# A transformer block with latent attention and experts on eight cores: scalar squared norm, four row groups, long-row loads, a new order

## What was changed

Six parts, in one edit:

- The squared norm of the residual after `mobius_add` is no longer computed from its mean and variance but from the scalars of the addition (rows 5, 6, 7 and 15 of `sf1`: the clamped denominator, two new sums and the squared hyperbolic tangent). The statistics' chain (`prep`) waits for these scalars (`sb`) at its start, and for the mean and variance (`ba1`) only at its step `g1`.
- The latent maxima have a semaphore of their own (`lats`): the local steps of the second attention wait for the local rows (4 transfers), and only the step that holds the latent scores waits for the latent rows (2).
- The latent scores of the first pass are issued as one step over both halves of the heads, with four row groups in turn, where it was two steps with two row groups each.
- The weights are laid out on the host so that each partition's data is one long row, several small ones are joined (`misc`, `wob`, `gate`, `w12`, `Bc`), and the number of transfers falls.
- `ORDER` is new on every engine.
- `KEEP` is new: other steps, other counts (94 before, 91 after).

```diff
 ORDER = {
     "PE": [
-        "AAKKnqqqqRnqhqhqaaqaaaaaaaaaaDooWWWWohhoWWWWWaaWWaaaaaaaaRaaRooNRFFooppppppmmmmmmmNmFFkkkkkkkkkwpwwpwpwp",
-        "ppwmmmmwmmmemeekkkeeekeekkkkekwwwwweweeweeeeeeeeeeeeeeeeeeeeeeeee",
+        "KAAKnqqqqRnqhqhqaaqaaaaaaaaaaDooWWWWohhoRaaWWWWaaaaaaaaWaaWWooNRRFFooppppppmmmmNmmFFmkkkkkkkkpkwwwwwpwpp",
+        "ppwmmemmemmemkkeeekeekeekkkkekwwwwweweeeweeeeeeeeeeeeeeeeeeeee",
...
 KEEP = {
-    ('a', 0, 0): 4, ('lc', 0, 1, 1): 3, ('a', 1, 0): 2, ('pol', 0, 0): 6, ('pol', 0, 1): 1, ('mT', 0): 6,
-    ('qk', 0, 0): 4, ('qk', 1, 0): 1, ('h0', 0): 38, ('nmT', 0): 4, ('warm', 0): 11, ('warm', 1): 4, ('ob', 1): 5,
-    ('Q', 0): 3, ('po', 0, 1): 2,
+    ('a', 0, 0): 5, ('b', 0, 0): 2, ('lc', 0, 1, 0): 5, ('lc', 1, 0, 0): 4, ('pol', 0, 0): 3, ('mT', 0): 7,
+    ('h0', 0): 35, ('nmL', 1): 5, ('warm', 0): 5, ('ob', 1): 1, ('lc', 0, 0, 0): 1, ('bias', 'v'): 2, ('rowsB',): 6,
+    ('mT2', 1): 2, ('warm', 1): 1, ('oo', 1): 7,
 }
...
-                for h in two:
-                    yield
-                    ps = take(pair, ("l", b, h), dve_max.at(b, f"lh{h}"))
-                    for t in range(2):
+                yield
+                ps = [take(pair, ("l", b, h), dve_max.at(b, f"lh{h}")) for h in two]
+                for t in range(2):
+                    for h in two:
                         for i, j, r, o in tiles(h):
                             m = 56 - 32 * t - 8 * j
-                            mm(ps[o, i, 0:256].rearrange("p (e t n) -> p e t n", e=2, t=2)[:, :, t, :], unit(r),
+                            mm(ps[h][o, i, 0:256].rearrange("p (e t n) -> p e t n", e=2, t=2)[:, :, t, :], unit(r),
                                ML[r, m:m + 64].unsqueeze(1).broadcast_to([32, 2, 64]), t == 0, False)
-                    for ee in range(2):
-                        for t in range(2):
+                for ee in range(2):
+                    for t in range(2):
+                        for h in two:
                             for i, r in groups(h):
-                                last = mm(ps[:, i, 128 * ee + 64 * t:128 * ee + 64 * t + 64],
+                                last = mm(ps[h][:, i, 128 * ee + 64 * t:128 * ee + 64 * t + 64],
                                           qk[r, ee, 512 + 128 * t:640 + 128 * t], qk[r, ee, 1280:1344], False, True)
-                    last.then_inc(*pe_max.mark(b, f"lh{h}"))
+                            if ee and t:
+                                last.then_inc(*pe_max.mark(b, f"lh{h}"))
...
-                    w.wait_ge(*rows[b % 2].at(b // 2))
+                    w.wait_ge(*(lats if v == 1 else rows)[b % 2].at(b // 2))
...
                 if late_x:
-                    w.wait_ge(*dve_fin.at(late_x[-1], "ba1"))
+                    w.wait_ge(*dve_fin.at(late_x[-1], "sb"))
...
-                yield from chain(s, u, PREP[:10], stt(a, mean, 256.0, mean, ALU.mult, ALU.mult), stt(ss, var, 256.0, a, ALU.mult, ALU.add),
+                if late_x:
+                    square = (tt(sf1[:, 6, :], sf1[:, 6, :], sf1[:, 15, :], ALU.mult),
+                              tt(ss, sf1[:, 6, :], sf1[:, 7, :], ALU.mult))
+                else:
+                    square = stt(a, mean, 256.0, mean, ALU.mult, ALU.mult), stt(ss, var, 256.0, a, ALU.mult, ALU.add)
+                yield from chain(s, u, PREP[:10], *square,
...
+                yield
+                if late_x:
+                    w.wait_ge(*dve_fin.at(late_x[-1], "ba1"))
+                yield from chain(s, u, ("g1", "g2"), tt(a, a, var, ALU.mult), ts(z, a, 1e-6, None, ALU.add))
...
-                          by(tt(cb, psi, xm, ALU.mult)), by(ts(t2, t2, 1.0, EPS, ALU.add, ALU.max)),
-                          recip(t1, t2), stt(ca, Aa, 1.0, t1, ALU.add, ALU.mult), by(tt(cb, cb, t1, ALU.mult)))
+                          by(tt(cb, psi, xm, ALU.mult)), by(ts(row(5), t2, 1.0, EPS, ALU.add, ALU.max)),
+                          recip(t1, row(5)), stt(ca, Aa, 1.0, t1, ALU.add, ALU.mult), by(tt(cb, cb, t1, ALU.mult)))
+                    if not half:
+                        yield
+                        yield from chain(s, b, ("sa", "sb"), tt(row(6), Aa, x2, ALU.add),
+                                         by(stt(row(7), t2, 1.0, t1, ALU.add, ALU.mult)))
...
                 for h in range(2):
-                    load(e, f"w1T{h}", wx[h][:, :, 0:256], chunks("w1T")[:, 4 * h:4 * h + 4])
-                    load(e, f"w2{h}", wx[h][:, :, 256:512], chunks("w2")[:, 4 * h:4 * h + 4])
-                load(e, "wo", wo[:, :, :], chunks("w_o"))
-                load(e, "bo", bo[:, :], A["b_o"].partition_broadcast(128))
-                load(e, "b1c", b1c, A["b1c"])
-                load(e, "brow1", brow[1], A["brow1"])
+                    load(e, f"w12{h}", WX[h], A[f"w12{h}"])
+                load(e, "wo", wob[:, :], A["wob"])
                 load(e, "wada1", wada[1], A["wada1"].rearrange("p (c n) -> p c n", c=2))
...
```

More of the change, by code:

```diff
@@ L35 @@
     "PE": [
-        "AAKKnqqqqRnqhqhqaaqaaaaaaaaaaDooWWWWohhoWWWWWaaWWaaaaaaaaRaaRooNRFFooppppppmmmmmmmNmFFkkkkkkkkkwpwwpwpwp",
-        "ppwmmmmwmmmemeekkkeeekeekkkkekwwwwweweeweeeeeeeeeeeeeeeeeeeeeeeee",
+        "KAAKnqqqqRnqhqhqaaqaaaaaaaaaaDooWWWWohhoRaaWWWWaaaaaaaaWaaWWooNRRFFooppppppmmmmNmmFFmkkkkkkkkpkwwwwwpwpp",
+        "ppwmmemmemmemkkeeekeekeekkkkekwwwwweweeeweeeeeeeeeeeeeeeeeeeeee",
     ],
     "DVE": [
[L40 to L44, removed]
+        "DssssssssPPPPPPPPPPPPPPPPPPPPPPPPPPPPPPPPPPPPPPPPPPPnnDnnnnnnnqqqqqqqqqnqnqqqnqnnqqnqnnhhnhqqqhGBqqqBqqq",
+        "qqqqqqGqqoooohhhoooooo1oDooooooooffffffhfffffffffffffDffffBffffPPfPPPPPPPfPPPPPPPPPfPffPPPPPPPPPPPPPPfPP",
+        "PPPPPPPPNNoooooNNooooNooNoNoooNoNoFFFDFFFFFFFFDFFFFooggggDgggggfggDgggfgggggggggggffgfgfffffffffffffffff",
+        "fffffpPPfPPPPfPPPfPfPPPPfPPPPPPPPDPDPfPPPPPPPPPPPPPpPPmPPPPmNNmmNNNNmNNmNmFFmFpFFFFFFFFFFFFBgggggggggggg",
+        "gggggggggggggggpwwwwwwwwwwwmpmmmmmmeeeeeepeeeeeeeeemeeeeeeeeeeewwwwwwwwwweweeeeeeeeeeeeeeeeeeeeeeeeeeeee",
+        "ee",
     ],
     "ACT": [
-        "PAAnnKnnnAKqqAqnqnnnnRhqhqaaaaqqaaaaaaoooWhhfffffWffWaaWWaaPaaaaaRNNaRNNooNRoggffggffgggfpffppPpppNNNNNk",
-        "kkggkggkgkkkggkppwppppweeeeekkkeeekekkkkkweweeeeeeeeeeee",
+        "PAAnnAKKnnnAqqqnqnnnnRhhqqaaaaqqaaaaaaoooWhhfffRfaafWffaaaPaaaaWNNaWWNNooNRRoggggffffgggpffpfppPppNNNNNk",
+        "kggkggkgkggkkkpkwpwppppeeeeeeekekkekkkekkkweweeeeeeeeeee",
     ],
     "POOL": [
-        "nnnnMGDfGNNgfNNgeeeeeeeeeeeeeeee",
+        "nnnnDGGMfNNgfNNgeeeeeeeeeeeeeeee",
     ],
     "SP": [
-        "****w*wmm*mmee",
+        "w***mmw*mmee",
     ],
@@ L175, in program @@
         bqkv = sb("bqkv", [128, 768])
-        wo = sb("wo", [128, 2, D])
-        bo = sb("bo", [128, D])
+        wob = sb("wob", [128, 3 * D])
+        wo, bo = wob[:, 0:512].rearrange("p (c n) -> p c n", c=2), wob[:, 512:768]
+        misc = sb("misc", [128, 1598])
+        two_of = lambda o, n: misc[:, o:o + 2 * n].rearrange("p (c n) -> p c n", c=2)
+        wgkv, wout, wrt = two_of(0, 256), two_of(512, 256), two_of(1024, 20)
+        b2, wr, ltm, sidx, bg = (misc[:, o:o + n] for o, n in ((1064, 256), (1320, 256), (1576, 16), (1592, 2), (1594, 4)))
         WG = sb("WG", [128, 2, 512])
@@ L289, in program @@
         two = (0, 1)
-        LOADS = ["cond", "idh", "wada0", "wada1", "brow0", "brow1", "b1c", "w1T0", "w1T1", "w20", "w21", "wqkv",
-                 "wo", "bo", "mf", "wat0", "wat1", "sidx", "gate0", "gate1", "w2c",
-                 *[f"B{r}" for r in range(6)], "wgkv", "ltm", "b2", "wr", "wout", "wrt", "bg", "WiT", "WoT"]
+        LOADS = ["cond", "idh", "wada0", "wada1", "brow0", "brow1", "w120", "w121", "wqkv", "wo", "mf", "wat", "gate",
+                 "w2c", "Bc", "misc", "WiT", "WoT"]
         loads = {n: (ctx.enter_context(nc.semaphore(f"d_{n}")), 16) for n in LOADS}
@@ L300, in program @@
         x_in = [landing(f"d_x{i}") for i in range(nb)]
-        rows = [landing(f"d_rows{i}", 6) for i in range(2)]
+        rows = [landing(f"d_rows{i}", 4) for i in range(2)]
+        lats = [landing(f"d_lats{i}", 2) for i in range(2)]
         xr_in, out_done = [landing(f"d_xr{i}") for i in range(2)], [landing(f"d_out{i}") for i in range(2)]
@@ L518, in gram @@
                             take(po, ("W", ic), act_gram.at(0, f"W{ic}"))
-                        w.wait_ge(*loads[f"w1T{f // 4}"])
-                        w.wait_ge(*loads[f"w2{f // 4}"])
+                        w.wait_ge(*loads[f"w12{f // 4}"])
                         v = wx[f // 4][:, f % 4, :]
@@ L527, in gram @@
                 bank = take(pg, ("b1p",), act_gram.at(0, "b1p"))
-                w.wait_ge(*loads["b1c"])
+                w.wait_ge(*loads["idh"])
                 for h in range(2):
@@ L679, in proj @@
                 turn4(bank, X[:, b % nb]).then_inc(*pe_proj.mark(b, "h0T"))
-                first(b, "wat0", "wat1")
+                first(b, "wat")
                 if not b:
@@ L700, in proj @@
                 for c in range(2):
```

(91 more changed lines are left out.)

27 lines of the change are left out of this document (10 added, 17 removed).

## The program it belongs to

```python
# 1. adaLN block in the Poincare ball (logmap0, expmap0, mobius_add act on rows)
ada = t_emb @ w_ada + b_ada
sh_msa, sc_msa, g_msa, sh_mlp, sc_mlp, g_mlp = split(ada, 6)
xn = layer_norm(logmap0(x));  xm = expmap0(xn * (1 + sc_msa) + sh_msa)
q, k, v = (logmap0(to_heads(plin(xm, w, b))) for w, b in qkv)      # 16 heads of 16
attn_out = plin(from_heads(expmap0(softmax(q @ k.T / 4) @ v)), w_o, b_o)
x = mobius_add(x, expmap0(g_msa * logmap0(attn_out)))              # the residual
xn = layer_norm(logmap0(x));  xm = expmap0(xn * (1 + sc_mlp) + sh_mlp)
ff = plin(plin(xm, w_f1, b_f1), w_f2, b_f2)                        # no activation between
h = mobius_add(x, expmap0(g_mlp * logmap0(ff)))
# 2. local attention (window 64) plus latent attention (64 latents, 8 heads), gated
out = sigmoid(gate_l) * local(h) + sigmoid(gate_r) * (remote(h) @ r_out_w)
x = x0 + out @ w_out
# 3. modulated projection, then a top-2 of 4 experts with rank-4 updates on shared weights
z = (x * ys) @ weight * d
x = x + sum_e w_e * (relu(z @ Wi.T + (z @ A_e.T) @ B_e.T) @ Wo.T)
```

## The kernel as it stood

| | |
|---|---|
| time, median of 2 | 251.8 us (251.11 and 252.49) |
| the profiled execution's own time | 248.12 us |
| its span on the slowest core | 246.1 us (the eight cores: 242.6 to 246.1) |
| TensorE busy | 221.1 us, 90% |
| VectorE busy | 136.3 us, 55% |
| ScalarE busy | 97.5 us, 40% |
| GpSimd busy | 27.7 us, 11% |
| mean granted TensorE clock, slowest core | 0.938 |
| the chain that ended last | TensorE 66%, VectorE 16%, ScalarE 9%, DMA 4%, issue 3% |
| DMA | 12.16 MB in 8938 packets, 7282 of them under 2 KB |

### One profiled run, no edit

The page is one execution under the profiler, slowest core; times in us unless marked ns, Lnnn a source line. Parts: engine busy times, 40 slices in busy tenths (PEclk is TensorE's granted clock), DMA queues, the critical chain, the costliest instruction groups (busy, mean ns, idle before and its releaser), DMA issues.

```text
span 246.1 us, 4945 instructions; the slowest of 8 cores (242.6 to 246.1 us)
## 1 busy us (share of the span) xinstructions
PE 221.1 (90%) x1952; PEld 159.9 (65%) x1952; DVE 136.3 (55%) x537; ACT 97.5 (40%) x222; POOL 27.7 (11%) x42
## 2 busy tenths in 40 slices
PE   3699959999997988979999998999799998988995
PEld 3568435674645655968674677877577667877874
DVE  3822798359289789988875856337160115313241
ACT  2034534961629960546230664630233452011220
POOL 4011070000030020200020100000000401300080
PEclk9956979999999999999997999999765999999999
DMA  5997992000000000000000090000000000001001
GB/s 119 274 303 148 332 241 82 3 0 0 3 0 1 3 0 0 4 0 0 3 5 3 10 331 7 3 0 4 3 3 0 3 0 4 0 0 45 0 0 43
DMA packets 8938, 12.16 MB, mean 49 GB/s; under 512 B 1602, under 2 KB 7282, under 8 KB 8916
## 3 DMA queue, kind: packets, MB, share of 16 engines
q1 hardware_dynamic: 8770, 11.82, 16.9%
q10 hardware_dynamic: 146, 0.04, 0.1%
HBM read 11.29 MB, written 0.52 MB: 48 GB/s over the span
## 4 chain that ended last, share of the span: by engine, by line
PE 66%; DVE 16%; ACT 9%; DMA 4%; issue 3%; SPq 0%; DVEq 0%; ACTq 0%
PE psg L410 27%; PE psq L410 25%; PE pso L410 10%; PE psg L413 4%; DMA ST<-in_wada 4%; ACT PQ L1510 2%; DVE nm L1025 2%; DVE JD L1038 1%; ACT QK L1510 1%; DVE M L1019 1%; DVE TU L1022 1%; DVE U L1022 1%; DVE sf L1022 1%; DVE sf L1019 1%; ACT xsT L1510 1%
## 5 line engine op out<-in xcount | busy, mean ns | idle before, releaser
L1510 ACT ACTIVATE PQ<-psq 128x1024 f32<-128x1024 f32 x28 | 27.8, 1026 | 16.9 <-PE psq L410 16.8
L410 PE MATMUL psq<-QK 32*64 32x128 f32 (+4 forms) x416 | 30.1, 314 | 0.0
L410 PEld LDWEIGHTS psq<-QK 32*128 32x128 f32 (+1 forms) x416 | 23.3, 173 | 5.6 <-issue 4.9
L1932 POOL TENSOR_TENSOR R<-R,rhoT 128x256 f32<-128x256 f32 x16 | 11.1, 725 | 86.9 <-ACT R L1510 86.9
L1025 DVE TENSOR_REDUCE nm<-psq 128x8 f32<-128x1024 f32 (+1 forms) x12 | 12.4, 1043 | 7.1 <-PE psq L410 7.1
L410 PE MATMUL pso<-PQ,Vg 128*32 128x256 f32 (+2 forms) x256 | 13.3, 343 | 0.4 <-ACT OTL L1513 0.4
L410 PE MATMUL psq<-ST 32*128 32x256 f32 x128 | 13.1, 400 | 0.0
L1022 DVE SCALAR_TENSOR_TENSOR R<-psg,R 128x512 f32<-128x512 f32 x4 | 2.8, 690 | 18.6 <-POOL R L1932 12.2
L410 PE MATMUL psg<-wqkv 128*128 128x128 f32 x100 | 12.8, 285 | 0.0
L410 PEld LDWEIGHTS psg<-wqkv 128*128 128x128 f32 x100 | 12.4, 202 | 0.2 <-issue 0.2
L410 PE MATMUL psg<-wqkv,M 128*128 128x512 f32 (+1 forms) x32 | 12.2, 521 | 0.3 <-ACT M L1513 0.3
(11 more groups left out here) (266 smaller groups left out, 427.6 us busy)
## 6 DMA issues: line engine op xcount, KB each, us to landing
QK<-in_w1T SPq DMA_DIRECT2D x2, 512.0 KB, 13.9
QK<-in_w SPq DMA_DIRECT2D x2, 512.0 KB, 14.3
WiT<-in_WiT SPq DMA_DIRECT2D x1, 1024.0 KB, 5.4
WoT<-in_WoT SPq DMA_DIRECT2D x1, 1024.0 KB, 7.9
ST<-in_wada SPq DMA_DIRECT2D x1, 768.0 KB, 8.9
wqkv<-in_wqkv SPq DMA_DIRECT2D x1, 768.0 KB, 11.4
R<-in_wada SPq DMA_DIRECT2D x1, 768.0 KB, 11.4
wat<-in_wat SPq DMA_DIRECT2D x1, 768.0 KB, 14.6
```

What stands on the lines that cost most here:

```text
L410: return e.matmul(o, lhsT, rhs, start=start, stop=stop, skip_group_check=True)
L1510: return e.activation(o, i, func, **kw)
L1932: e.tensor_tensor(R4, R4, rhoT[:, :], ALU.mult).then_inc(*pool_moe.mark(b, f"r{f}{j}"))
```

## A guess before measuring

The prediction took the kernel to be bound by TensorE's own order, busy for 90% of the span. Its terms, 2 + 2 + 1 + 0.5 = 5.5 us, less a little for reappearing gaps, gave 247.0 us, range 241.5 to 252.0.

## On the chip

New time over old: 0.9534, so faster.

The kernel after takes 240.2 us (median of 11 executions), beside 252.5 us for the kernel before (median of 10). The ratio found so is 0.9534, with an interval from 0.9473 to 0.9595: 4.7% faster.

The account below looks back on a forecast made before the run.

Parts of the forecast that it names:

- The latent row groups: Latent scores of both batches on TensorE's chain: interleaving both halves over four row groups gains 2 us for both.
- The clock: Half clock for ten microseconds after TensorE's gaps: full clock would save about 5 us; 1 us of it counted.
- the wait on part of the maxima: Second attention's local scores waiting only for local rows: gives little, as other work stood there.
- The new order: Batch 0's first expert steps between batch 1's maxima: covers two 0.85 us waits for scaled copies and some gap, 2 us.
- The squared norm from scalars: Statistics' chain may begin before the residual's update, but nearly full VectorE must still run those 2.4 us nearby: 0.5 us.
- The start: First wait, 8.86 us for the first weights: loads of long rows leave it nearly as it is, 0 us.
- The way to the other side: New order and moved fillers put a second ten-microsecond half-clock dip elsewhere: 254 us; slower by over 2% had chance 0.09.

## Review

### Why the prediction was wrong

The forecast was 247.0 us, faster, with a range down to 241.5; the kernel took 240.2 us. The direction was right and the size was off. **The main cause of the gain is TensorE's clock.** In the profiled executions the kernel before ran 17 to 20 us of each core's work after the first 60 us at a granted clock of 0.50 (1.2 of 2.4 GHz); the kernel after ran it at full clock, on all cores but for 3.4 us on one. The largest piece is the stretch from batch 0's second attention to batch 1's expert step: 72.4 us before, 64.1 after. Of those 8.3 us the latent row groups are 1.2 and the early expert steps with the partial wait 1.7, each by its own measurement. The other 5.4 are by difference, and they fit the 13.7 us at half clock that went from this stretch. With TensorE's start alone put back as before, four cores spent 13.7 us of another stretch at half clock and took 42.3 us for it, the other four none and 37.2: there 13.7 us at half clock cost 5.1. In the kernel before itself two cores had 20.5 us at half clock in the large stretch and took 74.7 us, where the other six had 13.7 and took 72.2 to 72.5.

- **The latent row groups, priced at 2 us, came as forecast.** The latent scores of the first pass, issued over four row groups in turn where it was two, went from 2.54 to 1.33 us in batch 1 and from 2.56 to 1.33 in batch 0: 2.4 us. The Trainium skill, "TensorE: Matmul & The Clock Gate", Part 3, has small matmuls at different row groups run side by side in the array; the trace agrees, as 64 matmuls took about half as long with four row groups in turn as with two.
- **The clock was counted at 1 us of a possible 5: this term was mis-sized.** The dip to half clock around the maxima of batch 1 went altogether, and so did the smaller one near 130 us, which six of the eight cores had, but for 3.4 us on one core. No single part does it. With the expert steps put back late, the stretch took 69.6 us; without nine fillers (matmuls whose results are dropped) ahead of batch 1's latent transposes and first scores, 66.7 us; either time half clock was back. The prediction had the clock fall after the waits for ScalarE's scaled copies. In the kernel before it fell on two of the eight cores ahead of the first of them: at 169.9 us where that wait ended at 171.3, and at 166.9 where it ended at 168.4. So the waits alone don't explain the dip, and what brings the clock down in each place stays open.
- **That the wait on part of the maxima would give little, "as other work stood there", is the step that failed.** It was true of the old order only. The other work was the expert steps, and the new order takes them away from that place. In the new order, with every score step waiting for all rows again, TensorE stood 6.4 us in two waits for the latent rows; the stretch that holds batch 0's maxima grew by 10.5 us (from 37.2) and the large one by 6.8 (from 64.1), and the 10.9 us beyond the waits go with half clock there. The new order itself was priced at 2 us, for the two waits of 0.85 us that it covers and a gap. Put into the kernel before without the partial wait, its early expert steps gave nothing (ratio 1.0025): TensorE stood 2.7 us for the latent rows, and 2.0 us for a copy of ScalarE's at the mixing step that moved with them. With the partial wait they gave 1.7 us. The prediction priced each part against the old order, but the parts need each other.
- **The squared norm from scalars was priced at 0.5 us and is worth about 8.** With mean and variance at the chain's start again, and VectorE's order with it, the profiled execution took 247.7 us beside 239.8. Some 2 to 3.5 us are the chain itself; 5.1 us come later, in the stretch of the first maxima, with 10.2 to 13.7 us at half clock on every core. TensorE waits there for ScalarE's copies, 2.0 us in place of 0.3; that this wait brings the dip isn't shown, as the four cores with the old start had the same dip with a wait of 0.3 us. The prediction held that VectorE must run the update somewhere near and that ScalarE's exponentials end at nearly the same time; it gave the next stage nothing.
- **The start, counted at 0, lost 5.1 us on the median core.** The bias step now comes first and waits for the load of `idh` until 6.0 to 7.3 us; before, fillers ran from 3.6 to 4.8 us on, when `x` landed. A piece of six small matmuls then took 1.07 us on a late core and 0.65 on an early one. The trace's first clock record is a rise to full clock, and it stands at 7.0 to 10.3 us on all cores before; after, at 11.6 to 13.3 us on three cores and at 21.4 to 29.1 us on the five late ones. With the old start put back ScalarE's first square came at 22.4 us (median) in place of 26.9. The size varies: over all nine traces the medians are 22.1 us with the old start and 26.1 with the new one. The long rows, 3658 packets for 8938, aren't the reason: they were in that run too. Nor do they show a gain, as the first square came at 21.8 us before. The Trainium skill, "TensorE: Matmul & The Clock Gate", Part 1, says of the clock that "the default state is throttled, and activity releases the throttle"; the trace agrees that the first matmuls of a core are the long ones, and that on a core with the old start and work from 4.4 us on the same six took 0.63 us at 10.6 us. When a core changes over differs, as a late one still had the long durations at 24 us.
- The way to the other side, a second dip moved elsewhere, didn't come in the profiled execution. It may have come to single cores in others: there some cores of 230 to 231 us had a mean clock of 0.970, as two of the four cores with the dip had when the old start was put back (230.0 and 231.0 us). No trace of those executions is kept.

The effects of taking one part out, about 3.6 us for the fillers, 5.5 for the early expert steps, 8 for the norm and over 17 for the partial wait, add up to far more than the gain of 12. So they are no shares of it: each says what is lost when one link goes.

### What to carry to other kernels

Where the profile shows TensorE at half its clock, price those stretches first, and price the parts of a change to them together, not one by one. A wait that costs nothing in the old order must be priced again in the new one: ask what work covers it now, and whether that work is being moved. A few fillers in a stretch of small matmuls can pay for more than they take (nine of them: 2.6 us net).

### What the runs showed of the hardware that I had not expected

The clock fell without any wait to speak of. With early expert steps and partial wait in the kernel before, TensorE was busy 5.00, 5.00 and 4.89 of three 5 us stretches on one core, mostly with small matmuls of 32 rows; the clock fell in the third (0.87 on average), and the next was granted 0.50. The kernel before had shown it too, on core 4, whose first wait for a scaled copy ended at 171.3 us (the stretch, then busy time of TensorE, its weight loads, VectorE, ScalarE and GpSimd, the granted clock, DMA):

```profile
165.00:170.00 5.00, 5.00 (x78) 4.09 (x78) 3.41 (x6) 0.00 (x0) 0.00 (x0) 0.99 0.01 2
170.00:175.00 5.00, 4.60 (x12) 2.61 (x10) 0.75 (x2) 0.84 (x2) 0.00 (x0) 0.50 0.01 2
```

The same program took a dip on some cores and not on others. With the old start put back, cores 1, 2, 5 and 6 spent 13.7 us at half clock in the stretch that holds batch 0's maxima, and the other four none; the stretch took 42.3 us on the ones and 37.2 us on the others, and nothing between. Without the nine fillers, which stand behind that stretch, core 6 alone had the same 13.7 us and 42.3 us there.

Nor is it the core that begins latest that stays slow at the start: of the cores after, one began at 5.95 us and had its first square at 28.0 us, another began at 6.85 us and had it at 23.1 us.

And the clock column can't be trusted in the first microseconds: it reads 1.00 up to 20 us on every core after, while six matmuls of the same shapes took 1.07 us on one core and 0.65 on another. The trace has no clock record there: on these two cores the first one stands at 29.1 and at 13.0 us.
